# Attention stage: penalty and row maximum in one VectorE instruction per head, and each slot's output scaled within its own slot

## The chip, the cores and the metric

The program runs on one core of a Trainium2 chip. A core has TensorE (matrix products into PSUM), VectorE (DVE), ScalarE (ACT), GpSimd (POOL) and SyncE (SP, which here only issues DMAs), each with a queue of its own that runs in order and waits on semaphores. The metric is the time of one execution on the device, in microseconds; lower is better.

## What is computed

Sixteen sequences of 128 tokens with 256 features pass two layers. Each layer adds `tanh(gate) * attention(layernorm(x), ctx)` and then `tanh(gate) * expert_feed_forward(layernorm(x))`. The part that is changed is the attention of the second layer, with 16 heads of 16 features:

```python
q = split_heads(layernorm(x) @ Wq.T + bq);  k = split_heads(ctx @ Wk.T + bk);  v = split_heads(ctx @ Wv.T + bv)
scores = einsum('bhqd,bhkd->bhqk', q / 4, k)
scores = scores + ((1.0 - attention_mask) * -10000.0)[:, None, :, :]
probs = softmax(scores, axis=-1)
x = x + tanh(g_xattn[1]) * merge_heads(einsum('bhqk,bhkd->bhqd', probs, v))
```

After it comes that layer's feed forward with 16 routed experts (4 of them picked per token) and a shared one.

## The kernel before

`attention_feed_forward` holds the attention and the feed forward of the second layer, as one list of instructions per engine, written out by hand. The attention goes through 16 **slots**, one per sequence (`B = 16`). A slot has 16 heads in 4 **strips** of 4 heads. Its steps are:

1. `scores(s)` on TensorE: 16 matmuls that write the scores of all heads, 128 queries by 128 keys each, into `score`, which is four banks of PSUM (2048 columns) and exists once. The wait of `scores(s + 1)` on `score_free` holds it back until VectorE has read the scores of slot s.
2. `soft(s, half)` on VectorE, for 8 heads at a time: one instruction (line 1295) adds the penalty `pen` to 1024 columns and writes `sc` in SBUF, then, behind a drain, a reduction (line 1298) takes the negated maximum of each head into `nmx` and signals `max_ready`. `score_free` is signalled by the first of the two.
3. `exps(s, g)` on ScalarE, strip by strip. In the even strips the exponential takes `nmx` as its bias, one instruction per head (line 1114). In the odd strips GpSimd has added `nmx` to the strip (`centre`, line 832), and one exponential covers the strip (line 1110).
4. `turn(s, g)` on TensorE transposes a strip into one of two banks of PSUM, `turned`; `keep_turned` copies it to `prT` in SBUF, on ScalarE for strips 0 to 2 and on VectorE for strip 3 (line 1304).
5. `values(s, g)` on TensorE multiplies by the values, which carry a column of ones, into `out_ps`; `keep_out` on ScalarE copies `out_ps` to `oT`; `turn_back(s)` transposes it back into the same bank, `out_ps` (line 922); `finish(s)` on VectorE takes the reciprocal of the sums (line 1310) and multiplies (line 1314) into `o_sb`; GpSimd adds that to `X` (line 840).

The bank `out_ps` is used by `values` and by `turn_back`, so `values(s, 0)` waits for `finish(s - 1)` (`o_ready`). The loop over s overlaps slots: in turn s VectorE makes the maxima of slot s while TensorE transposes and multiplies slot s - 1 and makes the scores of slot s + 1. In this kernel `turn_back` and `finish` are one turn further behind: in turn s they treat slot s - 2, between the first and the second half of `soft`.

Into the same loop are woven projections of the next four sequences (`project(early)` and `project(late)`, with `keep` on ScalarE or VectorE to take them from the one bank `proj`), and near its end the layer norm, the transposes and the router of the first quarter of the feed forward (`normalise`, `turn_xn`, `keep_hi`, `keep_lo`, `router`). A large projection (`q`, `k` or `v`) comes late in turns 0, 4, 5, 8 and 9, a small one (a transpose of x or of xn) in turns 2, 3, 6, 7, 12 and 13, and the router in turn 14. In turn 16 the feed forward starts: `gate_up(0)`, `hidden(0)`, the choice of experts for the first quarter (`route_groups`, `route_second`, `route_pick`, `route_largest`, `route_weights`), and then a loop of 48 steps of `gate_up`, `hidden`, `down`.

## Time and profile before

| | |
|---|---|
| three runs | 850.89, 851.43 and 852.59 us, median 851.43 |
| the profiled execution | 849.4 us, of which the span of the trace is 847.6 us |
| busy over the span | TensorE 92%, VectorE 60%, ScalarE 47%, GpSimd 27% |
| the 15 turns from slot 0 to slot 15 | 481.5 to 605.5 us, VectorE busy 101.7 of 124 us, TensorE 104.7 |

The profile gives times in microseconds from the start of the span. An instruction's duration reaches from its start to the end of its last write; the next one on the same engine may start before that. "Idle before, releaser" is the time in which the engine had nothing running ahead of this instruction, and what ended it. The share of busy time over the whole span says little on the attention stage, which is about 15% of it.

### The profile page before, as it was taken

Reading aid. Unit: us, or ns where it says so; the run is one execution under the profiler, and the core shown is the slowest. Engines: PE = TensorE matmul, PEld = TensorE weight load, DVE = VectorE, ACT = ScalarE, POOL = GpSimd, SP = SyncE. Lnnn points to the kernel's source line nnn. Section 1 sums busy time; section 2 is a strip of 40 time slices with the busy share of each in tenths; the row PEclk is TensorE's granted clock in tenths of the full one; section 3 lists DMA queues with packets and bytes.
Section 4 is the critical chain, followed back from the end, with each engine's and each line's share of the span. In section 5 each row is a group of like instructions: output and inputs, shape, how many; then the busy total and the mean of one; then the engine's idle time right before and its main releaser. Section 6 shows DMA issues by size and latency. Waiting matters only on the chain.

```text
span 847.6 us, 15310 instructions
## 1 busy us (share of the span) xinstructions
PE 776.9 (92%) x5406; PEld 625.7 (74%) x5406; DVE 506.0 (60%) x1159; ACT 399.9 (47%) x817; POOL 227.0 (27%) x208
## 2 busy tenths in 40 slices
PE   8667899999999999999999789996789999999997
PEld 7466487788887888888887455654568878888886
DVE  5588875465583333343342897978766665756644
ACT  5598554244462222222223688778635344243222
POOL 0079210046501332232234166764300000000000
PEclk9989999999999999999999999999999999999999
DMA  8478740033242334443332600102004023050140
GB/s 303 143 263 300 279 169 1 1 126 125 99 164 69 63 63 70 78 79 63 68 45 31 221 13 27 63 2 75 2 2 102 1 51 76 1 126 0 27 100 26
DMA packets 37512, 74.47 MB, mean 88 GB/s; under 512 B 4448, under 2 KB 25568, under 8 KB 35680
## 3 DMA queue, kind: packets, MB, share of 16 engines
q1 hardware_dynamic: 30288, 64.16, 24.0%
q0 software_dynamic: 7152, 9.34, 6.4%
q8 instruction: 46, 0.75, 0.4%
q14 instruction: 26, 0.21, 0.1%
HBM read 59.76 MB, written 19.01 MB: 93 GB/s over the span
## 4 chain that ended last, share of the span: by engine, by line
PE 54%; DVE 16%; ACT 8%; DVEq 4%; issue 4%; DMA 2%; ACTq 0%; POOLq 0%; SPq 0%
PE t_y_ps L2281 8%; PE f_y L1775 4%; PE a_turned L999 3%; PE a_score L977 2%; ACT a_hhi L1165 2%; PE t_gate L2251 2%; PE a_score L978 2%; PE a_score L979 2%; PE t_up L2262 2%; PE t_up L2263 2%; PE t_up L2261 2%; PE t_gate L2252 2%; PE t_gate L2253 2%; PE a_proj L876 2%; PE t_h_turned L2270 2%
## 5 line engine op out<-in xcount | busy, mean ns | idle before, releaser
L2221 POOL DMA_INDIRECT sums<-t_y,t_dest x39 | 60.9, 1561 | 168.4 <-DMA sums<-t_y,t_dest 81.3
L2316 ACT CAST t_xT_hi<-t_x_turned 128x256 fp32r<-128x256 f32 x39 | 14.5, 372 | 139.2 <-PE t_x_turned L2242 139.2
L2281 PE MATMUL t_y_ps<-W,t_hidT 128*128 x312 | 73.8, 379 | 0.8 <-ACT t_hidT L2326 0.8
L1165 ACT CAST a_hhi<-a_hid 128x512 fp32r<-128x512 f32 x48 | 29.8, 620 | 87.5 <-DVEq L1450 85.9
L2281 PEld LDWEIGHTS t_y_ps<-W,t_hidT 128*128 128x128 f32 x312 | 59.1, 190 | 10.5 <-issue 1.0
L1452 DVE TENSOR_TENSOR a_hlo<-a_hid,a_hhi 128x512 fp32r<-128x512 f32 x48 | 33.2, 693 | 35.1 <-ACT a_hhi L1165 35.1
L1154 ACT ACTIVATE a_act_g<-a_score 128x512 f32<-128x512 f32 x48 | 28.6, 596 | 46.4 <-PE a_score L979 45.9
L2345 DVE TENSOR_TENSOR t_hid<-t_act_g,t_up 128x512 f32<-128x512 f32 x39 | 28.5, 731 | 35.9 <-ACT t_act_g L2321 32.6
L832 POOL TENSOR_TENSOR a_sc<-a_sc,a_nmx 128x512 f32<-128x512 f32 x32 | 33.3, 1042 | 55.8 <-DVE a_nmx L1298 55.8
L1114 ACT ACTIVATE a_pr<-a_sc,a_nmx 128x128 f32<-128x128 f32 x128 | 40.8, 390 | 14.3 <-DVE a_nmx L1298 13.5
L2356 DVE TENSOR_SCALAR t_y<-t_y_ps,t_dest 128x256 f32<-128x256 f32 x39 | 18.9, 484 | 38.3 <-PE t_y_ps L2281 38.3
L1295 DVE TENSOR_TENSOR a_sc<-a_score,a_pen 128x1024 f32<-128x1024 f32 x32 | 39.0, 1218 | 4.3 <-PE a_score L891 3.1
L2337 DVE TENSOR_TENSOR t_xT_lo<-t_x_turned,t_xT_hi 128x256 fp32r<-128x256 f32 x39 | 16.5, 424 | 41.3 <-ACT t_xT_hi L2316 40.7
L1298 DVE TENSOR_REDUCE a_nmx<-a_sc 128x8 f32<-128x1024 f32 x32 | 39.0, 1220 | 2.9
L903 PE MATMUL a_turned<-cst,a_pr 128*128 128x128 f32 x256 | 38.9, 286 | 0.5 <-ACT a_prT L1120 0.5
L915 PE MATMUL a_out_ps<-a_prT,a_v 128*32 128x128 f32 x512 | 24.9, 288 | 15.5 <-issue 11.1
L470 ACT ACTIVATE W<-W,AT 128x128 f32<-128x128 f32 x128 | 38.1, 389 | 1.8 <-POOL W L378 1.8
L1683 POOL DMA_INDIRECT slot_tokens<-W,slots x32 | 34.4, 1075 | 14.9 <-issue 14.9
L2251 PE MATMUL t_gate<-whi_main,t_xT_hi 128*128 x78 | 36.8, 471 | 0.3
L903 PEld LDWEIGHTS a_turned<-cst,a_pr 128*128 128x128 f32 x256 | 28.0, 143 | 9.3 <-issue 6.0
L1444 DVE TENSOR_TENSOR a_hid<-a_score,a_cb 128x512 f32<-128x512 f32 x32 | 22.1, 690 | 20.9 <-PE a_score L979 15.7
L915 PEld LDWEIGHTS a_out_ps<-a_prT,a_v 128*32 128x32 f32 x512 | 11.2, 109 | 31.2 <-issue 24.2
(426 smaller groups left out, 2287.8 us busy)
## 6 DMA issues: line engine op xcount, KB each, us to landing
W<-in_w_dram SPq DMA_DIRECT2D x9, 1536.0 KB, 8.1
a_cb<-comb_rows SPq DMA_DIRECT2D x16, 512.0 KB, 8.2
W<-m_rows SPq DMA_DIRECT2D x14, 512.0 KB, 4.9
slot_tokens<-in_blank_rows_dram SPq DMA_DIRECT2D x1, 5031.0 KB, 20.5
t_x<-slot_tokens SPq DMA_DIRECT2D x39, 129.0 KB, 3.0
a_raw<-in_w_dram SPq DMA_DIRECT2D x3, 1536.0 KB, 6.7
X<-in_x_dram SPq DMA_DIRECT2D x4, 512.0 KB, 6.1
ctxT_all<-in_ctxT_dram SPq DMA_DIRECT2D x4, 512.0 KB, 8.7
```

Source lines behind the costliest of these rows:

```text
L470: last = act.activation(dmat[i % 2][:, q, k, r], expo[i % 2][:, q, k, r], ACT.Exp, bias=AT[:, at:at + 1], scale=-1.0)
L903: last = pe.transpose(turned[n % 2][:, i * 128:(i + 1) * 128], pr[s % 2][:, g, i], cst[:, C_ID:C_ID + 128])
L915: last = pe.matmul(out_ps[32 * i:32 * i + 32, g * 128:(g + 1) * 128], v1[c % 2][:, j, head], prT[g][:, i], start=True, stop=True, skip_gro ...
L1114: last = act.activation(pr[s % 2][:, g, i], sc[s % 2][:, g, i], ACT.Exp, bias=nmx[s % 2][:, g, i:i + 1])
L1165: act.copy(hhi[u % 2][:], hid[u % 2]).then_inc(hhi_ready, 1)
L1295: dve.tensor_tensor(part, score[:, half * 1024:(half + 1) * 1024].rearrange("p (h t) -> p h t", h=8), pen[c % 2][:, j:j + 1].broadcast_to( ...
L1298: dve.tensor_reduce(nmx[s % 2][:, 2 * half:2 * half + 2].rearrange("p r i -> p (r i)"), part, AX.X, ALU.max, negate=True).then_inc(max_rea ...
L1683: pool.indirect_dma_start(xg_dram, bass.IndirectOffsetOnAxis(ap=slots[:, k, s:s + 1], axis=0), XN[:, s, :], None).then_inc(done, 16)
L1775: last = pe.matmul(y_bank[use % 3][:, (j % 2) * D:(j % 2 + 1) * D], h_[q][:, j * 128:(j + 1) * 128], w_[:, down_cols(ht)], start=first, st ...
L2221: pool.indirect_dma_start(sum_dram, bass.IndirectOffsetOnAxis(ap=dest[p][:, 0:1].bitcast(U32), axis=0), y[p][:], None, compute_op=ALU.add) ...
L2251: pe.matmul(gate[p][:], xT_hi[p][:, k], W_hi[0][:, ds(e, 1), cols], start=(k == 0), stop=False)
L2281: last = pe.matmul(y_ps[p][:, 0:D], hidT[p][:, h], W[:, ds(e, 1), at:at + D], start=(h == 0), stop=(h == HT - 1))
```

## The change

It has two parts, and the line numbers behind the second move by one to three.

**The scores.** `soft` becomes `penalise`. One combined instruction per head adds the penalty, multiplies by -1, writes 128 columns of `sc` and gives the minimum of what it wrote, which is the negated maximum. There are 16 per slot. `max_ready` is signalled once per strip. `score_free` is gone: `scores(s + 1)`, the mask's DMA and the first two `gate_up` wait for `max_ready`. The exponentials take `scale=-1.0`, and `centre` subtracts `sc` from `nmx` instead of adding.

**The order.** `turn_back(s - 1)`, `keep_out(s - 1)` and `finish(s - 1)` now stand in turn s, behind the scores of slot s + 1. `values(s - 1, 3)` moves ahead of `scores(s + 1)`, `project(early)` behind `values(s - 1, 1)`. On VectorE `keep(late)` moves to the next turn, `keep_turned` goes between the two halves, `keep_lo` one turn later, and in the last turn `route_groups(0)` behind `keep_turned` and `finish(15)` ahead of `route_second(0)`. `turn_back(15)` comes behind `down(0)`.

```diff
@@ scores, SyncE, gate_up
-                wait(pe, score_free, 2 * s)
+                wait(pe, max_ready, 4 * s)
@@ tensor, loop
-            for s in range(B + 2):
+            for s in range(B + 1):
                 early, late = parts_of(s)
-                past = 1 <= s <= B
+                past = s >= 1
                 if past:
                     turn(s - 1, 0)
                     turn(s - 1, 1)
-                if s >= 2:
-                    turn_back(s - 2)
-                if past:
                     turn(s - 1, 2)
                 if s == B:
                     gate_up(0)
-                if s == B + 1:
-                    break
-                if early:
-                    project(early)
                 if past:
                     values(s - 1, 0)
                     values(s - 1, 2)
                     turn(s - 1, 3)
                     values(s - 1, 1)
+                if early:
+                    project(early)
+                if s == B:
+                    gate_up(1)
+                if past:
+                    values(s - 1, 3)
                 if s + 1 < B:
                     scores(s + 1)
+                if 1 <= s < B:
+                    turn_back(s - 1)
                 if late:
                     project(late)
...
-                if past:
-                    values(s - 1, 3)
-                if s == B:
-                    gate_up(1)
             for u in range(NU):
...
                 down(u)
+                if u == 0:
+                    turn_back(B - 1)
@@ scalar
-                        last = act.activation(pr[s % 2][:, g, i], sc[s % 2][:, g, i], ACT.Exp, bias=nmx[s % 2][:, g, i:i + 1])
+                        last = act.activation(pr[s % 2][:, g, i], sc[s % 2][:, g, i], ACT.Exp, bias=nmx[s % 2][:, g, i:i + 1],
+                                              scale=-1.0)
...
                 if s < B:
                     exps(s, 0)
                     exps(s, 1)
+                if s == PREP0 + 1:
+                    normalise(0)
                 keep(early)
+                if 1 <= s < B:
+                    keep_out(s - 1)
                 if s < B:
                     exps(s, 2)
                     exps(s, 3)
@@ vector
-            def soft(s, half):
+            def penalise(s, half):
+
                 c, j = s // CH, s % CH
                 if half == 0:
                     dve.wait_ge(score_ready, s + 1)
                     dve.wait_ge(pen_ready, c + 1)
-                wait(dve, exp_ready, 4 * (s - 2) + 2 * half + 2)
-                part = sc[s % 2][:, 2 * half:2 * half + 2].rearrange("p r i t -> p (r i) t")
-                dve.tensor_tensor(part, score[:, half * 1024:(half + 1) * 1024].rearrange("p (h t) -> p h t", h=8),
-                                  pen[c % 2][:, j:j + 1].broadcast_to([128, 8, 128]), ALU.add).then_inc(score_free, 1)
-                dve.drain()
-                dve.tensor_reduce(nmx[s % 2][:, 2 * half:2 * half + 2].rearrange("p r i -> p (r i)"), part, AX.X, ALU.max,
-                                  negate=True).then_inc(max_ready, 1)
+                for r in (2 * half, 2 * half + 1):
+                    wait(dve, exp_ready, 4 * (s - 2) + r + 1)
+                    for i in range(4):
+                        last = dve.tensor_tensor_reduce(sc[s % 2][:, r, i], score[:, r * 512 + i * 128:r * 512 + (i + 1) * 128],
+                                                        pen[c % 2][:, j], -1.0, 3e38, ALU.add, ALU.min,
+                                                        nmx[s % 2][:, r, i:i + 1])
+                    last.then_inc(max_ready, 1)
@@ vector, loop
                 if s < B:
-                    soft(s, 0)
-                if s >= 2:
-                    finish(s - 2)
+                    penalise(s, 0)
+                if past:
+                    keep(parts_of(s - 1)[1])
                 if s in (1, CH + 1):
                     normalise2(s // CH + 2)
-                if s < B:
-                    soft(s, 1)
-                keep(early)
-                if s == B:
-                    route_groups(0)
                 if past:
                     keep_turned(s - 1, 3)
                 if s == B - 1:
                     route_logits(0)
-                keep(late)
+                if s < B:
+                    penalise(s, 1)
+                if s in (PREP0 + 2, PREP0 + 3):
+                    keep_lo(0, s - PREP0 - 2)
+                keep(early)
+                if 1 <= s < B:
+                    finish(s - 1)
                 if s == PREP0 - 1:
                     statistics(0)
                 elif s == PREP0:
                     normalise(0)
-                elif s in (PREP0 + 1, PREP0 + 2):
-                    keep_lo(0, s - PREP0 - 1)
                 elif s == B:
+                    route_groups(0)
                     hidden(0)
+                    finish(B - 1)
                     route_second(0)
```

What one turn holds on VectorE is shown first, in turn 3. A name behind `waits` is that of the semaphore's number where it was first used, so `g_x_loaded…` at the reciprocal is `back_ready` and `added`. Before:

```order
L1295 TENSOR_TENSOR a_sc<-a_score,a_pen 128x1024 [waits a_exp_ready,a_pen_ready,a_score_ready]
L1298 TENSOR_REDUCE a_nmx<-a_sc 128x8
L1310 RECIPROCAL a_rs<-a_out_ps 128x16 [waits g_x_loaded2]
L1314 TENSOR_TENSOR a_o_sb<-a_out_ps,a_rs 128x128 x2
L1295 TENSOR_TENSOR a_sc<-a_score,a_pen 128x1024 [waits a_exp_ready]
L1298 TENSOR_REDUCE a_nmx<-a_sc 128x8
L1304 COPY a_prT<-a_turned 128x512 [waits a_pv_ready,a_turned_ready]
```

The same turn of VectorE with the change; left out are the further heads and strips of line 1298, which alternate in the same way:

```order
L1298 ISA a_sc,a_nmx<-a_score,a_pen 128x128 [waits a_exp_ready,a_pen_ready,a_score_ready]
L1298 ISA a_nmx 128x1
...
L1306 COPY a_prT<-a_turned 128x512 [waits a_pv_ready,a_turned_ready]
L1298 ISA a_sc,a_nmx<-a_score,a_pen 128x128 [waits a_exp_ready]
...
L1312 RECIPROCAL a_rs<-a_out_ps 128x16 [waits g_x_loaded3]
L1316 TENSOR_TENSOR a_o_sb<-a_out_ps,a_rs 128x128 x2
```

The combined instruction is two in VectorE's queue, one over 128 columns and one that writes the single column of `nmx`, so a slot has 32 where it had 4; the reciprocal and its two products moved from between the halves to the end of the turn.

On TensorE, turn 4 before, from the transposes of slot 3's last strip to the scores and the part behind them (`g_x_loaded3` is `oT_ready`):

```order
L922 MATMUL a_out_ps<-cst,a_oT 128x128 [waits g_x_loaded3]
...
L876 MATMUL a_proj<-a_XNT,a_w 128x512 [waits a_kept_act]
...
L915 MATMUL a_out_ps<-a_prT,a_v 32x128 [waits a_prT_act,g_x_loaded1,a_kept_dve]
...
L891 MATMUL a_score<-a_kbd,a_qT 128x256 [waits a_score_free]
L891 MATMUL a_score<-a_kbd,a_qT 128x256 x7
L876 MATMUL a_proj<-a_XNT,a_w 128x512 [waits a_kept_act]
...
L915 MATMUL a_out_ps<-a_prT,a_v 32x128 [waits a_prT_dve]
```

The same turn of TensorE with the change (`g_ctx_loaded` is `oT_ready`):

```order
L915 MATMUL a_out_ps<-a_prT,a_v 32x128 [waits a_prT_act,g_x_loaded2,a_kept_dve]
...
L876 MATMUL a_proj<-a_XNT,a_w 128x512 [waits a_kept_act]
L876 MATMUL a_proj<-a_XNT,a_w 128x512
L915 MATMUL a_out_ps<-a_prT,a_v 32x128 [waits a_prT_dve]
L915 MATMUL a_out_ps<-a_prT,a_v 32x128 x3
L891 MATMUL a_score<-a_kbd,a_qT 128x256 [waits a_max_ready]
L891 MATMUL a_score<-a_kbd,a_qT 128x256 x7
L922 MATMUL a_out_ps<-cst,a_oT 128x128 [waits g_ctx_loaded]
```

The turn back moved from ahead of the scores of the next slot to behind them, and the scores wait for the maxima instead of for the additions.

On VectorE at the end of the loop, before, from the groups of the router to the choice of experts and `hidden(1)`:

```order
L1368 TENSOR_SCALAR a_cur<-a_sg 128x64 [waits g_abs_ready]
...
L1304 COPY a_prT<-a_turned 128x512 [waits a_pv_ready,a_turned_ready]
L1439 TENSOR_TENSOR a_hid<-a_act_g,a_score 128x512 [waits g_std_ready]
L1452 TENSOR_TENSOR a_hlo<-a_hid,a_hhi 128x512 [waits g_w_added]
L1379 SCALAR_TENSOR_TENSOR a_cur<-a_oh,a_sbias 128x64
...
L1420 TENSOR_TENSOR a_comb<-a_sel,a_one 128x4x16
L1310 RECIPROCAL a_rs<-a_out_ps 128x16 [waits g_x_loaded0,g_x_loaded2]
L1314 TENSOR_TENSOR a_o_sb<-a_out_ps,a_rs 128x128 x2
L1439 TENSOR_TENSOR a_hid<-a_act_g,a_score 128x512 [waits g_std_ready]
```

The same place with the change:

```order
L1306 COPY a_prT<-a_turned 128x512 [waits a_pv_ready,a_turned_ready]
L1370 TENSOR_SCALAR a_cur<-a_sg 128x64 [waits g_exp_done]
...
L1441 TENSOR_TENSOR a_hid<-a_act_g,a_score 128x512 [waits g_shift_ready]
L1454 TENSOR_TENSOR a_hlo<-a_hid,a_hhi 128x512 [waits g_var_ready]
L1312 RECIPROCAL a_rs<-a_out_ps 128x16 [waits g_x_loaded1,g_x_loaded3]
L1316 TENSOR_TENSOR a_o_sb<-a_out_ps,a_rs 128x128 x2
L1381 SCALAR_TENSOR_TENSOR a_cur<-a_oh,a_sbias 128x64
...
L1422 TENSOR_TENSOR a_comb<-a_sel,a_one 128x4x16
L1441 TENSOR_TENSOR a_hid<-a_act_g,a_score 128x512 [waits g_shift_ready]
```

The groups of the router moved behind the last strip's copy and ahead of `hidden(0)`, and the scaling of slot 15 from behind the choice of experts to ahead of it.

## Rows read from the trace of the kernel before

**Rows 1.** The page, part 1: busy time, share of the span, instructions.

```profile
PE 776.9 (92%) x5406; PEld 625.7 (74%) x5406; DVE 506.0 (60%) x1159; ACT 399.9 (47%) x817; POOL 227.0 (27%) x208
...
DVE  5588875465583333343342897978766665756644
...
PEclk9989999999999999999999999999999999999999
```

**Rows 2.** Windows: the 15 turns; busy by engine (x instructions), clock, DMA share, GB/s.

```profile
481.50:605.50 124.00, 104.70 (x1058) 66.52 (x1056) 101.69 (x145) 98.98 (x234) 72.64 (x77) 0.97 0.09 31
```

**Rows 3.** Timeline of VectorE, a short turn: start, duration, line, tiles, idle before.

```profile
497.52 1.22 DVE L1295 TENSOR_TENSOR a_sc<-a_score,a_pen 128x1024 f32<-128x1024 f32 x1
...
499.96 0.68 DVE L1304 COPY a_prT<-a_turned 128x512 f32<-128x512 f32 x1
500.56 1.21 DVE L1295 TENSOR_TENSOR a_sc<-a_score,a_pen 128x1024 f32<-128x1024 f32 x1
...
503.78 0.26 DVE L1310 RECIPROCAL a_rs<-a_out_ps 128x16 f32<-128x16 f32 x1 [0.69 <-PE a_out_ps L922]
504.11 0.49 DVE L1314 TENSOR_TENSOR a_o_sb<-a_out_ps,a_rs 128x128 f32<-128x128 f32 x2
504.52 1.22 DVE L1295 TENSOR_TENSOR a_sc<-a_score,a_pen 128x1024 f32<-128x1024 f32 x1
...
605.48 1.23 DVE L1295 TENSOR_TENSOR a_sc<-a_score,a_pen 128x1024 f32<-128x1024 f32 x1 [1.31 <-PE a_score L891]
```

**Rows 4.** Timeline of VectorE, turn 9: the wait for the late part.

```profile
560.27 1.53 DVE L1249 TENSOR_SCALAR a_kbd<-a_proj,a_bqk,cst 128x512 f32<-128x512 f32 x2 [2.66 <-PE a_proj L876]
```

**Rows 5.** Timeline of TensorE and ScalarE, turns 1, 9 and 12 to 13.

```profile
503.09 0.66 PE L922 MATMUL a_out_ps<-cst,a_oT 128*128 128x128 f32 x4 [0.72 <-ACT a_oT L1125]
...
557.17 1.15 PE L891 MATMUL a_score<-a_kbd,a_qT 32*128 32x256 f32 x16
558.24 1.98 PE L876 MATMUL a_proj<-a_keyT,a_w 128*128 128x512 f32 x4
...
583.06 0.64 PE L915 MATMUL a_out_ps<-a_prT,a_v 128*32 128x128 f32 x16 [2.73 <-issue]
...
584.72 2.09 PE L891 MATMUL a_score<-a_kbd,a_qT 32*128 32x256 f32 x16
...
588.13 1.10 PE L903 MATMUL a_turned<-cst,a_pr 128*128 128x128 f32 x8
...
590.26 0.58 ACT L1120 COPY a_prT<-a_turned 128x512 f32<-128x512 f32 x1 [0.32 <-PE a_turned L903]
```

**Rows 6.** Timeline of VectorE: an operation that is two instructions.

```profile
629.28 0.09 DVE L1405 MATCH_VALUE_LOAD a_oh<-a_largest,a_cur 128x8 f32 x1
629.36 0.16 DVE L1405 MATCH_REPLACE8 a_oh<-a_largest,a_cur 128x16 f32<-128x16 f32 x1
629.43 0.08 DVE L1405 MATCH_VALUE_LOAD a_oh<-a_largest,a_cur 128x8 f32 x1
```

**Rows 7.** The page's groups: line, engine, operation, tiles, count, busy and mean ns.

```profile
L1314 DVE TENSOR_TENSOR a_o_sb<-a_out_ps,a_rs 128x128 f32<-128x128 f32 x32 | 7.8, 287 | 1.2
```

**Rows 8.** Timeline of the last turn: TensorE, then VectorE.

```profile
616.50 0.78 PE L977 MATMUL a_score<-a_hi,a_block0hi 128*128 128x512 f32 x1
616.77 0.19 DVE L1368 TENSOR_SCALAR a_cur<-a_sg 128x64 f32<-128x64 f32 x1
...
619.28 0.23 DVE L1556 TENSOR_TENSOR a_oh<-a_oh,a_gtmp 128x64 f32<-128x64 f32 x1
...
621.64 0.69 DVE L1304 COPY a_prT<-a_turned 128x512 f32<-128x512 f32 x1 [2.14 <-PE a_turned L903]
622.25 0.68 DVE L1439 TENSOR_TENSOR a_hid<-a_act_g,a_score 128x512 f32<-128x512 f32 x1
...
624.26 0.22 DVE L1379 SCALAR_TENSOR_TENSOR a_cur<-a_oh,a_sbias 128x64 f32<-128x64 f32 x1
...
632.29 0.68 DVE L1439 TENSOR_TENSOR a_hid<-a_act_g,a_score 128x512 f32<-128x512 f32 x1
```

31 lines of the change are left out of this document (14 added, 17 removed).

## The prediction

> **What bounds the kernel now.** The page's first part comes first: TensorE is busy for 92% of the span and VectorE for 60% [rows 1]. That says where the kernel as a whole is bound, and nothing of the attention stage, so the second view is a window on the 15 turns of its loop: 124.00 us, in which VectorE is busy for 101.69 and TensorE for 104.70 [rows 2]. Neither is full; the mean turn lasts 8.27 us and the two engines wait for each other in turns. The third view is VectorE's timeline. In a short turn, from 497.52 to 504.52, it has almost no hole: each half of `soft` takes 2.44 us (497.52 to 499.96), the copy of strip 3 0.60 (start to start), the scaling 0.74 (503.78 to 504.52), and 0.69 is idle ahead of the reciprocal, waiting for the turn back [rows 3]. 2 x 2.44 + 0.60 + 0.74 + 0.69 = 6.91, of 7.00. So a short turn is VectorE's own. Longer turns have waits placed by the order of its queue: 2.66 us for the late projection in turn 9 [rows 4], and on TensorE 2.73 us at 583.06 ahead of `values`, which needs the scaling of the slot before [rows 5]. The change attacks both.
>
> **The combined instruction.** A slot has 16 of them, and each is two in the queue, one over 128 columns and one that writes one column. Call P what a pair takes from its start to the next pair's start. The trace has no such pair; its nearest rows are these. Line 1314 also reads PSUM and writes 128 columns: one lasts 287 ns [rows 7], two of them 0.49 us together [rows 3], so the second starts 0.20 after the first. That is the first half of the pair. For the second half the nearest is an operation that is also two instructions: the load starts 0.08 before its partner, which starts 0.07 before the next load [rows 6]. P = 0.20 + 0.08 = 0.28. From below P is bounded by 0.20, if the second half costs nothing. From above, each waits for the one ahead to end: 0.287 + 0.085 = 0.37 with the load's duration, 0.287 + 0.16 = 0.45 with that of its partner. I take 0.28, because both nearest rows show instructions of this engine overlapping when nothing stands between them.
>
> The two halves of a slot then cost 16P = 4.48 us against 4.88: 0.40 less on VectorE. That is all this part brings, and a maximum of one strip is there after 4P = 1.12 us where 8 heads took 2.5.
>
> The Trainium skill speaks against it ("VectorE: DVE Perf Modes", sections "The DRAIN you can't avoid" and "Rules for kernel authors"): the next instruction does not start until the pipe is empty, so one should minimize the count of instructions; and its formula for fp32 `tensor_tensor`, (N + 151)/0.96, gives an estimate of 290 ns for 128 columns. On the duration the trace agrees (287 ns). By the rule P would be near the upper bound, and the time near 893 us; the start of the second line 1314, 0.20 after the first, is against it.
>
> **The new loop.** The order of the queues makes a ring. The scores of slot s + 1 wait for the last maximum of slot s, since `score` exists once. Before, they waited for the last addition, and the reduction (a good part of the 2.44), the copy of strip 3 and any kept parts ran on VectorE beside them. Now nothing of the kind is left behind the last maximum but `keep(early)`, for `finish(s - 1)` stands next, its turn back stands on TensorE behind those scores, and `penalise(s + 1, 0)` is queued behind `finish`. From the last maximum: TensorE starts 0.05 later (assumed, a semaphore's hop), its 16 scores take 1.07 (557.17 to 558.24), the turn back 0.66 [rows 5], and the reciprocal starts 0.03 after it (503.09 + 0.66 against 503.78) [rows 3, 5]: 1.83 us with VectorE idle. Then 0.74 for the scaling. The ring is 16P + 0.60 + 1.83 + 0.74 = 16P + 3.17 = 7.65 us, against 7.00 in the short turn.
>
> A second ring goes through strip 3. VectorE's copy in the middle of a turn needs `turn(s, 3)`, and the four turns now start only at the end of the turn back, 0.78 before the new turn. From 588.13 to 590.84 three strips are turned and copied, with a turn back of 0.55 between them; then come half of the 16 `values` (0.3) and the fourth strip (0.66) [rows 5]: 2.16 + 0.3 + 0.66 = 3.1. So the copy starts no earlier than 2.3 + 0.05 into the turn, which is 0.11 after 8P = 2.24. Where the turn before had a late part on TensorE, it comes between: 0.55 for a small one, 1.9 for a large one or the router [rows 5]. With M = 2.35, 2.90 or 4.25, a turn lasts the greater of 8P and M, plus 0.60 + 8P + 2.57:
> - A, nothing late before it (turns 2, 11, 12): 7.76.
> - C, a small part late before it (3, 4, 7, 8, 13, 14): 8.31.
> - B, a large one (1, 5, 6, 9, 10): 9.66. The late projection's wait on VectorE (2.66) is gone by this order, but TensorE's own late work is now inside the ring.
> - turn 0: 16P + 1.1 = 5.6. Added to turn 10 the statistics (2.0), to 11 the normalisation (0.85).
>
> Sum: 5.6 + 3 x 7.76 + 6 x 8.31 + 5 x 9.66 + 2.85 = 129.9 us, against 124.0: **5.9 us more**. The sum already holds the gains: two kept halves of `proj` no longer hold up the long turns, and the wait of `values` for the scaling is gone.
>
> **The end.** In the last turn `route_groups` (616.77 to 619.51, 2.74 us) filled the time in which VectorE waited for `gate_up(0)`. Now it stands between the copy of strip 3 and `hidden(0)`, and is paid in full. `finish(15)`, which stood behind the choice of experts, waits for a turn back behind `down(0)`: the chain `hidden(0)`, `hhi`, `hlo`, `down(0)`, turn back takes some 3.4 us from the start of `hidden(0)`, then 0.74 scaling, where `route_second` started 2.01 after `hidden(0)` (622.25, 624.26). The choice itself stays at 8.03 - 0.74 = 7.3. `hidden(1)` comes at 0.6 + 2.74 + 3.4 + 0.8 + 7.4 = 15.0 us after the start of the copy, against 632.29 - 621.64 = 10.65 [rows 8]. `gate_up` is held back behind it. 4.4 more; the copy itself comes 0.3 earlier counted from slot 15's first instruction. **4.1 us more**.
>
> The other edits cost nothing: the sign goes into fields of instructions that are there, GpSimd subtracts instead of adding and has 51 of 124 us free [rows 2], and the mask's DMA has slots to spare.
>
> Sum: 849.4 (the profiled execution; its span is 847.6) + 5.9 + 4.1 = 859.4. That execution lies 2.0 below the median of the three runs, 851.43, so the forecast is **861.5 us**.
>
> **The rivals.**
> - H, the pair is held: P = 0.37. Turns A and C both last 2.96 + 0.60 + 2.96 + 2.57 = 9.1, B 10.4, turn 0 7.0: 7.0 + 9 x 9.1 + 5 x 10.4 + 2.85 = 143.8, 19.8 more, and the end 4.8 more. 876 us. For it: each pair passes a state from one to the other, and the instruction is of a kind that this trace lacks. Against it: the load and its partner pass one too and do not wait. With P = 0.45 the sum is 893.
> - F, faster: the ring through strip 3 doesn't bind, because ScalarE and TensorE run further ahead than I draw them, and each turn is the greater of VectorE's ring, 16P + 3.17, and TensorE's own work of 8.7 in the four turns with two large parts (about what it does between the scores at 548.5 and 557.17). At P = 0.28: 5.6 + 10 x 7.65 + 4 x 8.7 + 2.85 = 119.8, 4.2 less, the end gives it back: 851. At P = 0.20, 16P + 3.17 = 6.37: 105.6, 18.4 less, 3.3 back: 836. Half way, P = 0.24, 7.0 a turn: 845. It decides from P below 0.27. For it: three copies by ScalarE set the 3.1, and their place ahead of `exps` is a free one. Against it: 1.83 of idle VectorE per turn remain in any case.
> - T, TensorE waits more, and its clock is lower: 16 scores took 2.09 us at 584.72 behind a wait of 2.73 where they otherwise take 1.15 [rows 5], and the mean granted clock over the 15 turns is 0.97 [rows 2]. If the scores and the turn back ran so in half of the turns, 1.7 each: 14 us more, 875.
>
> **How the numbers follow.** Forecast 0.42 (with neighbours up to 868), H 0.21, T 0.10, F 0.22, and 0.05 that gains and losses cancel. A measurement of this kernel tells some 0.2%, or 1.7 us, from no change: faster 0.22, same 0.05, slower 0.73. The likeliest case's own range is 855 to 868. The range takes in F with P near 0.24 at its lower end and H at its upper: 845 to 880; P = 0.20 with a free ring, and P = 0.45, stay out.
>
> **What would show it.** In the profile after: line 1298 with 256 and 256 instructions on VectorE, whose starts are 0.28 apart per pair; the reciprocal of line 1312 idle for some 1.8 us ahead of it and released by TensorE's turn back, in all of turns 1 to 15; the copy of strip 3 (line 1306) waiting for TensorE in turns 1, 5, 6, 9 and 10; no wait at the kept part of line 1249; slot 15 starting 130 us after slot 0; `hidden(1)` 15 us after the last copy of strip 3. The forecast falls if pairs start 0.24 apart or less, or if the last reciprocal's wait is short because ScalarE and TensorE got the turn back in ahead.

## The result, and the profile after

The changed kernel takes 870.42 us (median of four runs, 868.69 to 873.46) against 851.17 (four runs): ratio 1.0227, 95% interval 1.0194 to 1.0259. It is slower, 9 us more than forecast, inside the range. The profiled execution is the one of 873.46 us, with a span of 871.7 against 847.6: 24.1 us to account for. It is the longest of the four, and the profiled execution before (849.4) lies some 2 us below its median, so the profiles differ by more than the medians, which are 19.3 us apart.

The page, part 1, answers to [rows 1]; the clock row is in tenths of full speed over 40 slices.

```profile
PE 791.8 (91%) x5406; PEld 637.3 (73%) x5406; DVE 487.4 (56%) x1607; ACT 400.7 (46%) x817; POOL 228.9 (26%) x208
...
PEclk9879999999999999999999989998797999999999
```

VectorE is busy 18.6 us less than before, and TensorE 14.9 us more for the same 5406 instructions. So TensorE did not get more work; it did part of it more slowly. The windows (columns as in [rows 2]) say where the time went: from slot 0's first instruction to slot 15's, and from there to `hidden(1)`.

```profile
483.10:621.95 138.85, 113.65 (x1074) 72.71 (x1072) 84.22 (x568) 100.18 (x235) 73.12 (x77) 0.93 0.08 28
621.95:656.33 34.38, 24.43 (x164) 18.34 (x163) 15.58 (x90) 11.12 (x23) 4.22 (x5) 0.80 0.01 1
```

The 15 turns take 138.85 us where they took 124.00 [rows 2]. VectorE is busy for 17.5 us less in them (84.22 for 101.69) and they are still 14.85 us longer. Four milestones split the span; they are the start of slot 0's first instruction, of slot 15's, of VectorE's last copy of strip 3, and of `hidden(1)` [rows 3, 8].

| stretch | before | after | difference | predicted |
|---|---|---|---|---|
| up to slot 0 | 481.48 | 483.10 | +1.6 | 0 |
| slot 0 to slot 15 | 124.00 | 138.85 | +14.85 | +5.9 |
| slot 15 to the last copy | 16.16 | 19.13 | +2.97 | -0.3 |
| last copy to `hidden(1)` | 10.65 | 15.25 | +4.60 | +4.4 |
| `hidden(1)` to the end | 215.3 | 215.4 | +0.1 | 0 |

The first row of the table lies ahead of everything that was edited; its end is at 482 to 485.5 us in the experiments, whatever their order, and it is left aside.

VectorE's timeline in turns 2 and 3 answers to [rows 3]. Columns: start, duration, line, tiles; in brackets the idle time before and what ended it.

```profile
500.21 0.28 DVE L1298 CUSTOM_DVE_ANT_0 a_sc<-a_score,a_pen 128x128 f32<-128x128 f32 x1
500.42 0.08 DVE L1298 DVE_READ_ACCUMULATOR2_ANT a_nmx<- 128x1 f32 x1
500.42 0.29 DVE L1298 CUSTOM_DVE_ANT_0 a_sc<-a_score,a_pen 128x128 f32<-128x128 f32 x1
500.63 0.08 DVE L1298 DVE_READ_ACCUMULATOR2_ANT a_nmx<- 128x1 f32 x1
...
503.09 0.69 DVE L1306 COPY a_prT<-a_turned 128x512 f32<-128x512 f32 x1 [1.11 <-PE a_turned L903]
503.69 0.28 DVE L1298 CUSTOM_DVE_ANT_0 a_sc<-a_score,a_pen 128x128 f32<-128x128 f32 x1
...
507.96 0.26 DVE L1312 RECIPROCAL a_rs<-a_out_ps 128x16 f32<-128x16 f32 x1 [2.50 <-PE a_out_ps L922]
508.29 0.49 DVE L1316 TENSOR_TENSOR a_o_sb<-a_out_ps,a_rs 128x128 f32<-128x128 f32 x2
508.70 0.28 DVE L1298 CUSTOM_DVE_ANT_0 a_sc<-a_score,a_pen 128x128 f32<-128x128 f32 x1
...
512.75 0.69 DVE L1306 COPY a_prT<-a_turned 128x512 f32<-128x512 f32 x1 [2.29 <-PE a_turned L903]
...
517.35 0.26 DVE L1312 RECIPROCAL a_rs<-a_out_ps 128x16 f32<-128x16 f32 x1 [2.23 <-PE a_out_ps L922]
```

The pairs are 0.21 us apart, and half a slot takes 1.69 us instead of 2.44. But VectorE now waits twice in a turn: ahead of the copy of strip 3, for the fourth transpose (`turn(s - 1, 3)`), and ahead of the reciprocal, for the turn back. TensorE's timeline of turn 3 shows the other side, and answers to [rows 5].

```profile
505.52 1.36 PE L891 MATMUL a_score<-a_kbd,a_qT 32*128 32x256 f32 x16 [1.26 <-DVE a_nmx L1298]
506.81 1.11 PE L922 MATMUL a_out_ps<-cst,a_oT 128*128 128x128 f32 x4
507.72 1.06 PE L864 MATMUL a_proj<-cst,a_xn 128*128 128x128 f32 x4
508.57 1.61 PE L903 MATMUL a_turned<-cst,a_pr 128*128 128x128 f32 x8
...
512.06 0.66 PE L903 MATMUL a_turned<-cst,a_pr 128*128 128x128 f32 x4
...
513.50 0.43 PE L915 MATMUL a_out_ps<-a_prT,a_v 128*32 128x128 f32 x8 [0.43 <-DVE a_prT L1306]
515.27 1.15 PE L891 MATMUL a_score<-a_kbd,a_qT 32*128 32x256 f32 x16 [1.35 <-DVE a_nmx L1298]
516.35 0.96 PE L922 MATMUL a_out_ps<-cst,a_oT 128*128 128x128 f32 x4
```

It is one ring: fourth transpose, copy, second half of the maxima, scores, turn back, scaling, first half of the next slot, with the other transposes beside it. Behind the wait at 505.52 part of TensorE's work is slower: the turn back takes 1.11 us instead of 0.66, eight transposes 1.61 instead of 1.10 [rows 5]. The mean granted clock is 0.86 in turn 3. VectorE's waits over the 15 turns, in us, times and the longest; first after, then before.

```profile
DVE a_rs L1312 <- PE a_out_ps L922: 28.1, 14, 3.2
DVE a_prT L1306 <- PE a_turned L903: 22.1, 12, 2.9
DVE a_sc L1298 <- PE a_score L891: 1.6, 1, 1.6
DVE a_sc L1298 <- issue: 1.6, 2, 1.3
```

```profile
DVE a_kbd L1249 <- PE a_proj L876: 5.0, 2, 2.7
DVE a_rs L1310 <- PE a_out_ps L922: 4.4, 5, 1.3
DVE a_lo L1346 <- ACT a_hi L1142: 4.4, 2, 2.6
DVE a_sc L1295 <- PE a_score L891: 3.1, 4, 1.3
```

The waits for the keys [rows 4] and for ScalarE's half are gone, 9.4 us; the waits ahead of the reciprocal and of the copy, 4.7 us together before, are 50 now. The last turn answers to [rows 8], VectorE:

```profile
641.08 0.69 DVE L1306 COPY a_prT<-a_turned 128x512 f32<-128x512 f32 x1 [8.04 <-PE a_turned L903]
641.68 0.18 DVE L1370 TENSOR_SCALAR a_cur<-a_sg 128x64 f32<-128x64 f32 x1
...
644.49 0.69 DVE L1441 TENSOR_TENSOR a_hid<-a_act_g,a_score 128x512 f32<-128x512 f32 x1
...
648.14 0.26 DVE L1312 RECIPROCAL a_rs<-a_out_ps 128x16 f32<-128x16 f32 x1 [1.54 <-PE a_out_ps L922]
...
656.33 0.68 DVE L1441 TENSOR_TENSOR a_hid<-a_act_g,a_score 128x512 f32<-128x512 f32 x1
```

The groups of the router, 2.8 us from 641.68 to 644.49, stand behind a copy that had waited 8.04 us.

### The profile page after: what moved, and what is told of

It is laid out like the page before. It is cut to its first block, busy times and chain, and to the rows that moved or that the text cites. A ratio compares the mean times of both kernels' runs of the same rounds, so it can differ in the third digit from the quotient of the medians.

```text
span 871.7 us, 15726 instructions
## 1 busy us (share of the span) xinstructions
PE 791.8 (91%) x5406; PEld 637.3 (73%) x5406; DVE 487.4 (56%) x1607; ACT 400.7 (46%) x817; POOL 228.9 (26%) x208
## 4 chain that ended last, share of the span: by engine, by line
PE 36%; DVE 15%; issue 14%; DMA 8%; ACT 8%; POOL 5%; DVEq 2%; POOLq 1%; ACTq 0%; SPq 0%
DMA sums<-t_y,t_dest 6%; PE t_y_ps L2284 5%; POOL slot_tokens L1686 4%; PE a_turned L903 3%; PE a_turned L999 3%; PE a_score L977 2%; PE a_proj L876 2%; ACT a_hhi L1165 2%; PE a_score L978 2%; PE a_score L979 2%; DVE a_hlo L1454 2%; PE a_score L891 2%; DVE a_sc L1298 2%; ACT a_prT L1120 2%; DVE a_hid L1451 2%
## 5 line engine op out<-in xcount | busy, mean ns | idle before, releaser
L1165 ACT CAST a_hhi<-a_hid 128x512 fp32r<-128x512 f32 x48 | 29.8, 620 | 89.7 <-DVEq L1452 88.1
L1298 DVE CUSTOM_DVE_ANT_0 a_sc<-a_score,a_pen 128x128 f32<-128x128 f32 x256 | 56.4, 286 | 3.2 <-PE a_score L891 1.6
L903 PE MATMUL a_turned<-cst,a_pr 128*128 128x128 f32 x256 | 41.2, 300 | 6.7 <-ACT a_prT L1120 6.7
L832 POOL TENSOR_TENSOR a_sc<-a_nmx,a_sc 128x512 f32<-128x512 f32 x32 | 33.4, 1044 | 49.2 <-DVE a_nmx L1298 49.0
L903 PEld LDWEIGHTS a_turned<-cst,a_pr 128*128 128x128 f32 x256 | 32.0, 155 | 16.3 <-issue 11.9
L915 PE MATMUL a_out_ps<-a_prT,a_v 128*32 128x128 f32 x512 | 27.5, 289 | 9.6 <-DVE a_prT L1306 5.0
L1446 DVE TENSOR_TENSOR a_hid<-a_score,a_cb 128x512 f32<-128x512 f32 x32 | 22.1, 690 | 22.1 <-PE a_score L979 18.8
L1120 ACT COPY a_prT<-a_turned 128x512 f32<-128x512 f32 x48 | 26.8, 585 | 15.7 <-PE a_turned L903 15.6
L1306 DVE COPY a_prT<-a_turned 128x512 f32<-128x512 f32 x16 | 11.1, 691 | 36.0 <-PE a_turned L903 36.0
```

The source lines that it names most:

```text
L832: pool.tensor_tensor(part, nmx[s % 2][:, g].rearrange("p (i o) -> p i o", o=1).broadcast_to([128, 4, 128]), part, ALU.subtract).then_inc(c ...
L903: last = pe.transpose(turned[n % 2][:, i * 128:(i + 1) * 128], pr[s % 2][:, g, i], cst[:, C_ID:C_ID + 128])
L1120: act.copy(prT[g][:].rearrange("p h t -> p (h t)"), turned[g % 2][:]).then_inc(prT_act, 1)
L1165: act.copy(hhi[u % 2][:], hid[u % 2]).then_inc(hhi_ready, 1)
L1298: last = dve.tensor_tensor_reduce(sc[s % 2][:, r, i], score[:, r * 512 + i * 128:r * 512 + (i + 1) * 128], pen[c % 2][:, j], -1.0, 3e38, A ...
```

## The experiments

Each run is given as its median, its ratio to the kernel before, and the 95% interval of that. "The loop" is the time from slot 0 to slot 15 in its profile, 124.00 before and 138.85 after. Four runs share a chip; between such groups only the ratios are compared.

### The two parts, one at a time

The question was whether the order costs (theory O) or the instruction (theory I). The first kernel is the one before with `penalise` in place of `soft`, and the waits and signs that go with it:

```diff
-                    soft(s, 0)
+                    penalise(s, 0)
...
-                wait(pe, score_free, 2 * s)
+                wait(pe, max_ready, 4 * s)
```

> The combined instruction alone, in the order of the kernel before (the scores wait for the last maximum). Theory O (the order costs, the instruction gains): VectorE has 16 x 0.21 = 3.4 us a slot in place of 4.9, 1.5 us less in each of 16 turns; TensorE is busy for 104.7 of the 124 us, so only about a third of these 24 us comes through: about 843 us, ratio 0.990. Theory I (the instruction costs, because the scores now wait for the last maximum instead of the last addition): about 865 us, ratio 1.016 or more, and then the order is close to neutral.

Measured: 842.11 us, 0.9901 (0.9863 to 0.9938), loop 117.02, as theory O has it. The reverse, the order of the changed kernel with `soft` and `score_free`:

```diff
-                    penalise(s, 0)
+                    soft(s, 0)
...
-                wait(pe, max_ready, 4 * s)
+                wait(pe, score_free, 2 * s)
```

> The new order alone, with the addition and the reduction of the kernel before (the scores wait for the last addition, which ends 1.22 us ahead of the last maximum). Theory O: the ring through the turn back and the third strip is there too; per turn 0.75 us more for the second half and 1.22 less idle ahead of the reciprocal, 0.5 less than with the combined instruction: about 863 us, ratio 1.014. Theory I: no more than the 4.6 us of the end: 855 us or less, ratio 1.005.

Measured: 869.44 us, 1.0211 (1.0179 to 1.0243), loop 135.47. Theory O holds and I falls: the instruction alone makes the kernel 1% faster, the order alone 2.1% slower, as much as both together. In the old order VectorE's 19 us less of busy time shorten the loop by 7; in the new order they shorten nothing. The order alone costs 6 us more than I expected. Its loop is 11.5 us longer than before at the same mean granted clock, 0.97, so the order costs without a lower clock. The windows of the two loops, first the instruction alone, then the order alone:

```profile
481.98:599.00 117.02, 104.88 (x1058) 66.29 (x1056) 82.59 (x564) 97.67 (x234) 72.72 (x77) 0.97 0.09 33
```

```profile
484.79:620.26 135.47, 108.32 (x1073) 67.86 (x1071) 104.06 (x148) 99.03 (x234) 73.06 (x77) 0.97 0.08 28
```

### The end

```diff
+                if s == B:
+                    route_groups(0)
                 if past:
                     keep_turned(s - 1, 3)
...
                 elif s == B:
-                    route_groups(0)
                     hidden(0)
-                    finish(B - 1)
...
                     route_weights(0)
+                    finish(B - 1)
```

> The changed kernel with the last turn as before on VectorE: the router's groups ahead of the copy of strip 3, and the scaling of slot 15 behind the choice of experts. Theory: the interval from the last copy of strip 3 to hidden(1) goes from 15.25 us back to about 10.7, and the whole is 4.5 us shorter, 866 us, ratio 1.017. Rival: in the changed kernel another engine sets the end (the turn back behind down(0), or the gate_up), and the whole stays within 1 us of 870.

Measured: 867.60 us, 1.0191 (1.0160 to 1.0221). In its profile VectorE:

```profile
641.79 0.69 DVE L1306 COPY a_prT<-a_turned 128x512 f32<-128x512 f32 x1 [4.03 <-PE a_turned L903]
642.40 0.68 DVE L1441 TENSOR_TENSOR a_hid<-a_act_g,a_score 128x512 f32<-128x512 f32 x1
...
652.45 0.68 DVE L1441 TENSOR_TENSOR a_hid<-a_act_g,a_score 128x512 f32<-128x512 f32 x1
```

From the copy to `hidden(1)` it is 10.66 us, 4.6 less, and the wait ahead of the copy is 4.03 instead of 8.04, because the groups fill it again. The span is 4.0 less, with slot 0 starting 0.75 later. The theory holds by the profile; the ratios, whose intervals overlap, do not show it by themselves.

### Which step of the order

First, whether it is the turn back and the scaling in their own slot (O1). This kernel takes from the changed one all of the order but these two and the end. Of the diff, some of the lines that only leave their old place are not shown:

```diff
@@ on the kernel with the combined instruction in the old order: tensor
-                if early:
-                    project(early)
                 if past:
                     values(s - 1, 0)
                     values(s - 1, 2)
                     turn(s - 1, 3)
                     values(s - 1, 1)
+                if early:
+                    project(early)
+                if s == B:
+                    gate_up(1)
+                if past:
+                    values(s - 1, 3)
@@ vector
                 if s >= 2:
                     finish(s - 2)
+                if past:
+                    keep(parts_of(s - 1)[1])
...
+                if past:
+                    keep_turned(s - 1, 3)
...
                 if s < B:
                     penalise(s, 1)
+                if s in (PREP0 + 2, PREP0 + 3):
+                    keep_lo(0, s - PREP0 - 2)
                 keep(early)
```

> The combined instruction and the order of the changed kernel, but for the turn back and the scaling, which stay one turn behind as before, and the end, which is as before. Theory O1 (the turn back and the scaling inside the ring of their own slot are what costs): within 3 us of the run with the combined instruction in the old order, about 845 us, ratio 0.993. Rival O2 (the early projection behind the values, the last values ahead of the scores and the kept parts' places cost): about 862 us, ratio 1.013, as much as the changed kernel without its end.

Measured: 865.79 us, 1.0175 (1.0144 to 1.0206), loop 132.48. O1 falls, and the time lies beyond what rival O2 has: most of the loss is there with the turn back a turn behind. So the steps were moved one by one. From the changed kernel, the copy taken back behind the second half:

```diff
-                if past:
-                    keep_turned(s - 1, 3)
-                if s == B - 1:
-                    route_logits(0)
                 if s < B:
                     penalise(s, 1)
+                if past:
+                    keep_turned(s - 1, 3)
+                if s == B - 1:
+                    route_logits(0)
```

> The changed kernel with VectorE's copy of strip 3 behind the second half of the heads instead of between the halves; nothing else. Theory C (the copy's place is the cost: it waits for TensorE's fourth turn, some 4 us into the turn, and the second half of the maxima, with it the next scores, stands behind it): a turn is then the greater of 3.4 and 4, plus 0.6 for the copy, 0.2 for the last values, 1.1 scores, 0.7 turn back, 0.74 scaling, about 7.3 us where it was 8.9 in a turn with nothing late: 20 to 24 us less, about 848 us, ratio 0.998. Theory V (the last values ahead of the scores, or the early projection behind the values, cost): within 5 us of the changed kernel, 866 to 870, ratio 1.02.

Measured: 860.45 us, 1.0107 (1.0076 to 1.0137), loop 129.33. It gives back 1.2%, 10 us, half of what theory C expected. The waits in its loop:

```profile
DVE a_rs L1312 <- PE a_out_ps L922: 34.0, 14, 4.2
DVE a_v L1257 <- PE a_proj L869: 4.2, 3, 1.6
DVE a_prT L1306 <- PE a_turned L903: 3.0, 4, 1.2
```

The copy's wait fell from 22.1 to 3.0 us, but the reciprocal's grew from 28.1 to 34.0 and the late values' part now waits for 4.2: of 19 us, 10 moved to the next waits of the same ring. The same step, put into the kernel with the combined instruction in the old order:

```diff
+                if past:
+                    keep_turned(s - 1, 3)
                 if s < B:
                     penalise(s, 1)
                 keep(early)
...
-                if past:
-                    keep_turned(s - 1, 3)
```

> The combined instruction in the old order, with one step moved: VectorE's copy of strip 3 between the halves, as in the changed kernel. Theory C: the second half waits for TensorE's fourth turn, and where an early projection stands ahead of that turn (twelve turns) for this too; at least 15 us more than the 842 of the combined instruction alone, 860 us, ratio 1.012 or more. Theory V: within 3 us of 842, ratio 0.991.

Measured: 884.95 us, 1.0395 (1.0367 to 1.0424), loop 153.34, the slowest of all. The copy's place alone adds 36 us to a loop of 117. There the early projection still stands ahead of the fourth transpose, so the copy waits behind it too (26.6 us in 14 turns, where it was 4.7), and with it the second half of the maxima and the next scores (TensorE waits 29.8 us for the maxima). TensorE's granted clock is lower as well:

```profile
485.52:638.86 153.34, 117.08 (x1058) 76.31 (x1056) 83.51 (x565) 101.43 (x234) 73.34 (x77) 0.88 0.07 25
```

TensorE is busy for 117.08 us with 1058 instructions, which took 104.88 at 0.97. The two other steps, each alone on the same kernel. The last values ahead of the scores:

```diff
+                if past:
+                    values(s - 1, 3)
                 if s + 1 < B:
                     scores(s + 1)
...
-                if past:
-                    values(s - 1, 3)
```

> The combined instruction in the old order, with one step moved: values(s - 1, 3) on TensorE ahead of the next scores. These now wait for the copy of strip 3, which stands behind the last maximum and the early kept part. Theory C: 0.6 for the copy and 0.2 for the values per turn at most where VectorE sets it, about 6 us in all: 848 us, ratio 0.998. Theory V: most of the 24 us between the combined instruction alone and the same with all the moves but the turn back: 860 us or more, ratio 1.012.

Measured: 850.39 us, 0.9989 (0.9966 to 1.0011), loop 124.00: 7 us, as theory C had it; the maxima's wait for the scores went from 6.0 to 13.7 us. The early projection behind the values:

```diff
-                if early:
-                    project(early)
                 if past:
                     values(s - 1, 0)
                     values(s - 1, 2)
                     turn(s - 1, 3)
                     values(s - 1, 1)
+                if early:
+                    project(early)
```

> The combined instruction in the old order, with one step moved: the early projection on TensorE behind values(s - 1, 1). Theory C: the projection comes later for the engine that keeps it, and the third strip earlier; no cost, 839 to 844 us, ratio 0.991. Theory V: it delays the next scores by waiting where it filled a hole: 850 us or more, ratio 1.000.

Measured: 853.61 us, 1.0040 (1.0019 to 1.0062), loop 126.37. Here theory V was right, and theory C, my own, was wrong. The projection is needed by VectorE in the same turn, behind its second half, and now comes too late:

```profile
DVE a_v L1257 <- PE a_proj L869: 11.0, 4, 3.5
DVE a_kbd L1250 <- PE a_proj L876: 8.8, 2, 4.9
```

That is 19.8 us for the kept parts, against 5.7 with the combined instruction alone. The three steps cost 36, 7 and 9 us of the loop one by one, but 15.5 together (132.48 - 117.02, with VectorE's parts kept later). My reading, which no run tests by itself: with the projection out of its way the fourth transpose comes earlier, so the copy costs far less. Last, what the turn back in its own slot costs without the copy between the halves; from the kernel with the copy behind, end and projection go back:

```diff
+                if early:
+                    project(early)
                 if past:
                     values(s - 1, 0)
...
                     values(s - 1, 1)
-                if early:
-                    project(early)
...
-                    route_groups(0)
                     hidden(0)
-                    finish(B - 1)
```

> The combined instruction with the turn back and the scaling in their own slot and the last values ahead of the scores, as in the changed kernel, but the copy of strip 3 behind the second half, the early projection ahead of the values and the end as before. It stands against the run in which only the last values went ahead of the scores (850). Theory R (the ring last maximum, copy, values, scores, turn back, scaling is some 3.4 + 0.6 + 0.2 + 1.1 + 0.7 + 0.7 = 6.7 us plus hops, under TensorE's 7 us a turn with the waits that scaling one turn behind causes): 848 to 851, ratio 0.999. Rival R2 (the ring adds an idle VectorE of 1.8 us and more ahead of each reciprocal and holds the next maxima): 856 us or more, ratio 1.007, no better than the changed kernel with its copy behind and its end restored, 856.

Measured: 853.83 us, 1.0057 (1.0037 to 1.0077), loop 127.13. It lies between the two. Against the run with the values ahead (0.9989) the turn back and the scaling in their own slot cost 0.7%, 3 us of the loop. (VectorE's kept parts stand elsewhere too; a run below finds that to make no difference.) The reciprocal waits for 27.7 us in 14 turns, nearly what the prediction had, and the copy for 11.2 where it was 4.1. But the loop is only 3 us longer: the waits of the other kernel for scores, keys and ScalarE's half (13.7, 7.0 and 5.8 us) are gone or down to 1.6. The window of this loop, in which TensorE has four instructions more than in the changed kernel's:

```profile
483.39:610.52 127.13, 104.17 (x1078) 67.15 (x1076) 83.86 (x568) 98.89 (x235) 72.86 (x77) 0.99 0.09 30
```

These runs also give one way from the changed kernel to the combined instruction alone, step by step:

| taken back | ratio from, to | loop from, to |
|---|---|---|
| the copy's place | 1.0227, 1.0107 | 138.85, 129.33 |
| the early projection and the end | 1.0107, 1.0057 | 129.33, 127.13 |
| turn back and scaling (and VectorE's kept parts) | 1.0057, 0.9989 | 127.13, 124.00 |
| the last values | 0.9989, 0.9901 | 124.00, 117.02 |

The copy's place is the largest part of it. In another sequence the shares would be others, as the single steps above show.

### Better than both?

Three kernels start from the combined instruction in the old order. VectorE's kept parts as in the changed kernel:

```diff
+                if past:
+                    keep(parts_of(s - 1)[1])
...
+                if s in (PREP0 + 2, PREP0 + 3):
+                    keep_lo(0, s - PREP0 - 2)
...
-                keep(late)
...
-                elif s in (PREP0 + 1, PREP0 + 2):
-                    keep_lo(0, s - PREP0 - 1)
```

> The combined instruction in the old order, with VectorE's kept parts as in the changed kernel: keep(late) in the next turn behind the first half, keep_lo one turn later. Theory K: VectorE's two waits for the late keys (5.7 us) and two for ScalarE's half (5.3) go; TensorE's next early projection finds its bank free about as before: 836 to 840 us, ratio 0.985. Rival: the early projection, which stands ahead of the values, waits for the bank, and it is slower than 842: 848 us, ratio 0.998.

Measured: 842.62 us, 0.9901 (0.9880 to 0.9921), loop 117.20: no difference to the combined instruction alone, and neither of the two expectations. The two waits that were to go are gone (11 us), but the reciprocal's grew from 9.6 to 15.9 and the scores' from 6.0 to 10.6. The scaling behind three strips:

```diff
-                    penalise(s, 0)
+                    penalise(s, (0, 1, 2))
...
-                    penalise(s, 1)
+                    penalise(s, (3,))
```

> The combined instruction in the old order, with VectorE's scaling of slot s - 2 behind three strips of slot s instead of two. In the old order it waits 13.7 us in ten turns ahead of the reciprocal for the turn back. Theory: the third strip's 0.85 us fill up to 0.85 of each such wait, 6 to 8 us of VectorE, of which half comes through: 838 us, ratio 0.986. Rival: the values wait for the scaling (scaled 0.85 later where VectorE was not waiting), so TensorE loses what VectorE gains: 842 to 846, ratio 0.992.

Measured: 847.41 us, 0.9963 (0.9943 to 0.9982), loop 121.92: the rival's side, and worse than it said. The reciprocal's wait halved, 9.6 to 4.7, but the scores' rose to 10.4 and the copy's to 11.0. The same with `keep_lo` one turn later:

```diff
+                if s in (PREP0 + 2, PREP0 + 3):
+                    keep_lo(0, s - PREP0 - 2)
...
-                elif s in (PREP0 + 1, PREP0 + 2):
-                    keep_lo(0, s - PREP0 - 1)
```

> The run with the scaling behind three strips, and keep_lo one turn later besides. Theory: VectorE's two waits of 2.6 us for ScalarE's half go, 2 to 5 us less than that run: 834 to 836 us, ratio 0.982. Rival: the router's transposes and the first gate_up then come later by as much: no difference to that run.

Measured: 840.01 us, 0.9876 (0.9857 to 0.9896), loop 114.43, the fastest loop of all. It is 7 us faster than the run before it, where 2 to 5 were expected, but that run came out slower than its own forecast, so the time is 4 to 6 us above the one expected. It beats both kernels, by 1.2% and 3.4%. Its window:

```profile
484.12:598.55 114.43, 101.60 (x1058) 64.63 (x1056) 82.43 (x565) 96.86 (x233) 72.83 (x77) 1.00 0.10 34
```

The mean granted clock of this loop is 1.00. Whether it beats the combined instruction alone is not settled (0.9876 against 0.9901, the intervals overlap), nor why `keep_lo` brings 7.5 us of the loop where its waits were 4.8; the clock (0.96 to 1.00, TensorE busy 105.80 and 101.60) goes with 4 of them.

## Why the prediction was right, and where its numbers were not

The direction and both places were right: the loop's ring and the end. But that slower was forecast, and nearly by the right size, rests on two errors that partly cancelled. With the measured P = 0.21 the prediction's own drawing gives 4.5 + 3 x 7.21 + 6 x 7.76 + 5 x 9.11 + 2.85 = 121.1 us for the 15 turns (turn 0, then A, C, B and what was added to turns 10 and 11), 2.9 less than before, and with the end about 853 us in all, 1.2 above the median before and less than the 1.7 us that the prediction can tell from no change. The loop took 138.85. So the rest of the turns was drawn 17.8 us too short, and P, 0.07 too large, hid half of that. That is luck; what was right is which waits bind. The steps, one by one:

**The pair.** P was taken as 0.28 us and is 0.21, the lower bound to a hundredth. The first half was read rightly from the product's two instructions [rows 3, 7]; the second half costs nothing, unlike that of [rows 6], because the read starts in the moment in which the next head does (500.42). "The forecast falls if pairs start 0.24 apart or less" named a sign of being wrong, and it came; the time did not follow, since the waits grew by more. Rival H is out: the next pair starts before the one ahead ends, 286 ns long, 211 ns apart. The Trainium skill says that the next instruction does not start until the pipe is empty ("VectorE: DVE Perf Modes", "The DRAIN you can't avoid"); these starts disagree with it. The same section adds that an instruction that is not held starts earlier, which the prediction left out and with which these starts agree.

**The ring through the scores and the turn back.** 1.83 us were drawn from the last maximum to the reciprocal in all of turns 1 to 15. In turns 1 to 14 it is 32.5 us together, 2.3 on average (1.83 to 3.24), 6.9 more than 14 times 1.83; in turn 15, which has no scores of a next slot ahead of its turn back, there is no wait. The mechanism was right; the size was taken at TensorE's full clock. In turn 1 the scores take 2.09 us and the turn back 1.12.

**The ring through strip 3.** M was mis-sized. The copy starts 2.35, 2.90 or 4.25 us into the turn by the drawing, 45.7 us together for turns 1 to 14; it was 52.3. Turns 1, 3, 4 and 13 are each 1.15 to 1.30 beyond the drawing. VectorE waits ahead of the copy in 12 of the 14 turns; the prediction's list of signs named five. In turns 11 and 12 the copy starts at 1.69 and 1.70, right behind the first half, so there this ring does not bind at all, where 2.35 was drawn. Turn 3 shows the clock in it: of 4.05 - 2.90 = 1.15, eight transposes give 0.5 (1.61 for 1.10) and the small part behind the turn back 0.3 (0.85 to the next start for 0.55). The rest is not divided.

**The turns.** In us:

| group | turns | predicted | measured |
|---|---|---|---|
| 0 | 0 | 5.6 | 5.22 |
| A | 2, 11, 12 | 7.76, 8.61, 7.76 | 8.49, 9.87, 8.04 |
| C | 3, 4, 7, 8, 13, 14 | 8.31 each | 9.39, 9.16, 8.40, 8.39, 9.00, 9.18 |
| B | 1, 5, 6, 9, 10 | 9.66 each, 11.66 in turn 10 | 11.89, 10.32, 9.54, 10.32, 11.64 |

The sum of 138.85 against 129.9 comes out by parts: the copy's start +6.6; the second half and the copy, 2.37 us instead of 2.84, -6.6; the wait ahead of the reciprocal +6.9; turn 0 -0.4; and 2.4 more in turns 10 and 11 than the statistics and the normalisation were given. Of these, 1.0 is the normalisation itself, 1.84 us where 0.85 was put, and 1.3 are a wait that I had cost at nothing. Slot 12 waits for its penalty. GpSimd makes the penalty of slots 12 to 15 in turn 11, and it is now queued behind the addition of the scaled output, which moved to the end of the turn (GpSimd first, then VectorE):

```profile
592.75 0.73 POOL L843 TENSOR_TENSOR X<-X,a_o_sb 128x256 f32<-128x256 f32 x1 [1.70 <-DVE a_o_sb L1316]
593.56 2.04 POOL L800 TENSOR_SCALAR a_pen<-a_pen 128x512 f32<-128x512 f32 x1
...
595.73 0.29 DVE L1298 CUSTOM_DVE_ANT_0 a_sc<-a_score,a_pen 128x128 f32<-128x128 f32 x1 [1.30 <-issue]
```

The penalty is done at 595.60, and slot 12 starts at 595.73. The kernel before has this wait too, and shorter; there the penalty ends at 579.60:

```profile
577.68 1.92 POOL L800 TENSOR_SCALAR a_pen<-a_pen 128x512 f32<-128x512 f32 x1
...
579.69 1.23 DVE L1295 TENSOR_TENSOR a_sc<-a_score,a_pen 128x1024 f32<-128x1024 f32 x1 [0.74 <-issue]
```

So 0.56 of the 1.30 came with the change. "GpSimd has 51 of 124 us free" is a share of busy time and says nothing of when one result is due.

**Rival T** (TensorE waits more, lower clock), given 0.10, was no rival but part of the outcome. The granted clock of the loop is 0.93 against 0.97, and TensorE is busy for 113.65 us with 1074 instructions, where the kernel with the turn back in its own slot has 1078 in 104.17 at 0.99. How much of these 9.5 us the loop pays is not known, and the order alone made the loop 135.47 at 0.97, so the lower clock is not what makes the order slow. From slot 15 to the last copy the clock is 0.72 against 0.89. The copy of turn 15 starts 7.55 us into the turn, where the drawing with the router has 4.25; these are the 3.3 us that this stretch cost beyond the prediction. TensorE during the router's 16 short matmuls, after and before:

```profile
620.82:624.24 3.42, 3.42 (x19) 3.42 (x17) 2.43 (x19) 0.00 (x0) 1.17 (x2) 0.50 0.01 2
```

```profile
605.33:607.20 1.87, 1.87 (x20) 1.86 (x16) 1.63 (x2) 0.13 (x1) 0.00 (x0) 1.00 0.00 0
```

A granted clock of 0.50 is the lower of the two levels, 1.2 GHz. TensorE had no gap in this stretch and stayed there for the three strips behind it (2.97 us, where two took 1.10 [rows 5]):

```profile
624.24 2.97 PE L903 MATMUL a_turned<-cst,a_pr 128*128 128x128 f32 x12
```

**The end.** 15.0 us were predicted from the copy to `hidden(1)`, 15.25 measured, and undoing the two moves gave 4.6 back. This step was right in mechanism and size: the intermediate term for `finish(15)` too, 3.65 us from `hidden(0)` to the reciprocal for 3.4.

**Rival F** (the ring through strip 3 doesn't bind) is out: it binds in 12 of 14 turns. Its number for P = 0.20, 836 us, needed an order in which VectorE's pace counts; the kernels that come near it (842, 840) have the old order.

What stays open: how much each step of the order costs by itself inside the changed kernel, beyond the copy's place (1.2%). The steps interact, so the one way down that was measured is one division of several. Nor was the clock tried by itself.

## What to carry to other kernels

When an order is changed, walk every ring that goes through two engines with its waits, and ask for each moved step what is queued behind it: a copy that waits for another engine costs more than itself if the signal that releases that engine stands behind it. Try a faster instruction alone, in the order that is there, before building an order around it; here the instruction was worth 1% and the order took 2%. Draw such rings with TensorE's durations at the lower clock as well as at the full one. And when a forecast comes out near, put the measured terms back into its sum: here that showed two errors of opposite sign.

## What the runs showed of the hardware

- The combined instruction with its read of the accumulator over 128 columns costs VectorE 0.21 us a head, in both orders. They are 286 ns and 84 ns long, but the read runs beside the next head's work. Two plain instructions over 1024 columns took 2.44 us where eight pairs take 1.69.
- TensorE's granted clock over the loop was lowest where TensorE was idle longest, but the idle time does not tell it. It was 0.88 with 36 us idle of a loop of 153.3, and 1.00 with 13 of 114.4. Yet it was 0.97 with 27 idle (the order alone), 0.93 with 25 (the changed kernel, and the same with its end as before), and 0.96 to 0.99 in the nine others, with 12 to 24 idle. The same 1058 instructions were busy for 101.6 us at 1.00 and 117.1 at 0.88: 15.5 us, where the loops differ by 39.
- Work without a gap can run at the lower level from its first to its last instruction: the router's 16 matmuls took 3.42 us at a granted clock of 0.50 in the changed kernel, and 1.87 at 1.00 in the kernel before.
